# An expert layer's routing in two halves, with rows sent together with their norm and token number, and results scattered to the output

### Which function is being tuned?

```python
x = x + jnp.tanh(g_ffn[1]) * _L1_ffn_ref(_layernorm(x, axis=-1), w_gate, w1, w2)

# _L1_ffn_ref: S = 1792 tokens, E = 8 experts, capacity = S / E = 224
logits = x @ w_gate
gates = jax.nn.softmax(logits, axis=-1)
idx1 = jnp.argmax(gates, axis=-1)
mask1 = jax.nn.one_hot(idx1, E)
locations1 = jnp.cumsum(mask1, axis=0) - mask1
mask1 = mask1 * (locations1 < capacity)
...
h = jax.nn.gelu(jnp.einsum('ecd,edf->ecf', dispatched, w1))
expert_out = jnp.einsum('ecf,efd->ecd', h, w2)
combined = jnp.einsum('sec,ecm->sm', combine_weights, expert_out)
```

### What does the change do?

The residual tile gets four more columns per row: mean, reciprocal deviation, the token's weight and its number. The router's product is turned round (weights stationary, 448 tokens moving) and transposed back, and routing is done in two halves of eight tiles; the scatter of a half starts when its slots are known, and takes residual rows. The whole residual is first stored to the output. SyncE loads the rows back in four quarters from the same block; they are normalised after loading, and transposed a quarter at a time between the experts, whose loop is unrolled. VectorE adds each expert's weighted result to its rows, and GpSimd scatters these to the output by the token number in the row; a number out of bounds (an empty slot) is skipped. The second buffer and the combining block are gone.

```diff
-    k.resid = sb("resid", [TT, NT, D])
+    k.rows_all = sb("rows_all", [TT, NT, ROW])
+    k.resid = k.rows_all[:, :, 0:D]
...
+            sp.dma_start(k.out.rearrange("(t b) s d -> (b s) t d", b=2), k.resid[:, :, :]).then_inc(k.out_kept, 16)
             for par in range(2):
                 load_expert(k, sp, par, par, k.w1_loaded, k.w2_loaded)
+            sp.wait_ge(scattered, 16 * NT)
+            for q in range(GROUPS):
+                sp.dma_start(k.slots[:, 4 * q:4 * q + 4, :], k.dispatch[q * GC:(q + 1) * GC, :].rearrange(
+                    "(t p) d -> p t d", p=TT)).then_inc(k.rows_in[q], 16)
...
             for t in range(NT):
+                if t % HALF_T == 0:
+                    g.wait_ge(indices, t // HALF_T + 1)
                 g.indirect_dma_start(k.dispatch, bass.IndirectOffsetOnAxis(ap=k.put_i[:, t:t + 1], axis=0),
-                                     k.normed[:, t, :], None).then_inc(scattered, 16)
-            g.wait_ge(scattered, 16 * NT)
+                                     k.rows_all[:, t, :], None).then_inc(scattered, 16)
...
-                    last = pe.matmul(k.bank(4, (0, TT), EXPERTS, t * EXPERTS), k.normed_t[:, c, t * TT:(t + 1) * TT],
-                                     k.w_router[:, c, :], start=(c == 0), stop=(c == DK - 1))
+            def wide(g):
+                pe.wait_ge(copied, C0 + DK * (g + 1))
...
+                    last = pe.matmul(wide_bank(g), k.w_router[:, c, :], k.normed_t[:, c, g * GC:(g + 1) * GC],
+                                     start=(c == 0), stop=(c == DK - 1))
+                last.then_inc(wide_full, 1)
+            def back(g):
+                pe.wait_ge(wide_read, g + 1)
+                for t in range(4):
+                    at = (4 * (g % 2) + t) * EXPERTS
+                    last = pe.transpose(logits_bank(g // 2)[:, at:at + EXPERTS],
+                                        k.logits_t[:, g, t * TT:(t + 1) * TT], k.ident[0:EXPERTS, 0:EXPERTS])
...
+            turn(0)
+            turn(1)
+            wide(0)
+            turn(2)
+            wide(1)
+            back(0)
+            turn(3)
+            wide(2)
+            back(1)
+            wide(3)
+            back(2)
             pe.wait_ge(consts, 3)
...
+            count(0)
+            back(3)
+            count(1)
...
+            v.wait_ge(k.out_kept, 16)
+            for h in range(2):
+                route(h)
...
+            turn(0)
+            for e in range(EXPERTS):
...
+                last.then_inc(expert_done, 1)
+                if e in TURN_BEHIND:
+                    turn(TURN_BEHIND[e])
...
+            for t in range(NT):
+                g.wait_ge(mixed, t + 1)
+                g.indirect_dma_start(rows, bass.IndirectOffsetOnAxis(ap=k.slots[:, t, TOKEN_AT:ROW].bitcast(I32),
+                                                                     axis=0),
+                                     k.slots[:, t, 0:D], None, bounds_check=TOK - 1, oob_is_err=False
+                                     ).then_inc(out_done, 16)
...
+                    v.scalar_tensor_tensor(out=k.slots[:, t, 0:D], in0=k.bank(4 + e % 2, (0, TT), D, half * D),
+                                           scalar=k.slots[:, t, WEIGHT_AT:WEIGHT_AT + 1], in1=k.slots[:, t, 0:D],
+                                           op0=ALU.mult, op1=ALU.add).then_inc(mixed, 1)
...
-def moe_combine(k):
```

More of the change, by code:

```diff
@@ L39 @@
 LN_EPS = 1e-5
+ROW, MEAN_AT, RSTD_AT1, WEIGHT_AT, TOKEN_AT = D + 4, D, D + 1, D + 2, D + 3
 HD0 = 16
@@ L2246 @@
 assert CAP == 2 * TT
+NO_TOKEN = 1 << 20
 def moe_memory(k, s):
@@ L2253, in moe_memory @@
     k.ff = [sb(f"ff{n}", [P, FC, CAP]) for n in range(2)]
-    k.back = sb("back", [TT, NT, D])
+    k.slots = sb("slots", [TT, NT, ROW])
     k.w_router = sb("w_router", [P, DK, EXPERTS])
-    k.zeros = sb("zeros", [P, D])
+    k.logits_t = sb("logits_t", [EXPERTS, NT // 4, 4 * TT])
+    k.empty_row = sb("empty_row", [P, ROW])
     k.earlier = sb("earlier", [TT, TT], BF16)
@@ L2287, in moe_route, with turned_bank, wide_bank, logits_bank @@
     nc, i = k.nc, k.i
-    norm = k.norm.start()
-    k.dispatch = nc.dram_tensor("dispatch_scratch", (SLOTS + TOK, D), F32, kind="Internal").ap()
-    k.expert_out = nc.dram_tensor("expert_scratch", (SLOTS, D), F32, kind="Internal").ap()
+    norm = k.norm.start_rows()
+    k.dispatch = nc.dram_tensor("dispatch_scratch", (SLOTS + TOK, ROW), F32, kind="Internal").ap()
     k.w1_loaded, k.w2_loaded = k.sems("m_w1_loaded0", "m_w1_loaded1"), k.sems("m_w2_loaded0", "m_w2_loaded1")
[L2292 to L2295, removed]
+    k.rows_in = k.sems(*(f"m_rows_in{q}" for q in range(4)))
+    k.out_kept, = k.sems("m_out_kept")
+    turned, copied, T0, C0 = norm.turned, norm.copied_a, NT // 4, NT // 4
+    (ld, consts, own_p, emptied, wide_full, wide_read, logits_full, shifted, exp_done, chosen,
+     counted, indices, scattered, vec, casts) = k.sems(*("m0_" + n for n in (
+         "ld", "consts", "own_p", "emptied", "wide_full", "wide_read", "logits_full", "shifted",
+         "exp_done", "chosen", "counted", "indices", "scattered", "vec", "casts")))
+    GROUPS, GC, HALF_T = NT // 4, 4 * TT, NT // 2
+    def turned_bank(g, c):
+        return k.bank(2 * (g % 2) + c, (0, P), GC)
+    def wide_bank(g):
+        return k.bank(4 + g % 2, (0, EXPERTS), GC)
+    def logits_bank(h):
+        return k.bank(6 + h, (0, TT), HALF_T * EXPERTS)
+    def counts_bank(h):
+        return k.bank(h, (0, TT), HALF_T * EXPERTS)
     with nc.Block() as block:
@@ L2309, in _ @@
+            for q in range(GROUPS):
+                sp.dma_start(k.slots[:, 4 * q:4 * q + 4, :], k.dispatch[q * GC:(q + 1) * GC, :].rearrange(
+                    "(t p) d -> p t d", p=TT)).then_inc(k.rows_in[q], 16)
         @block.gpsimd
         def _(g):
-            g.memset(k.zeros[:, :], 0.0).then_inc(consts, 1)
+            g.memset(k.empty_row[:, :], 0.0).then_inc(own_p, 1)
+            g.memset(k.earlier[:, :], 1.0).then_inc(own_p, 1)
+            g.wait_ge(own_p, 2)
+            g.iota(k.empty_row[:, TOKEN_AT:ROW].bitcast(I32), [[0, 1]], base=NO_TOKEN, channel_multiplier=0
+                   ).then_inc(consts, 1)
@@ L2312, in _ @@
             g.memset(k.ones_tt[:, :], 1.0).then_inc(consts, 1)
-            g.memset(k.earlier[:, :], 1.0).then_inc(own_p, 1)
             g.iota(k.expert_i[:, :], [[1, EXPERTS]], base=0, channel_multiplier=0).then_inc(casts, 1)
-            g.iota(k.token_i[:, :], [[TT, NT]], base=SLOTS, channel_multiplier=1).then_inc(casts, 1)
-            g.wait_ge(own_p, 1)
+            g.iota(k.token_i[:, :], [[TT, NT]], base=0, channel_multiplier=1).then_inc(casts, 1)
             g.affine_select(out=k.earlier[:, :], in_=k.earlier[:, :], compare_op=ALU.is_ge, fill=0.0, base=-1,
@@ L2326, in _ @@
-            g.wait_ge(scattered, 16 * NT)
+                                     k.rows_all[:, t, :], None).then_inc(scattered, 16)
         @block.tensor
         def _(pe):
-            norm.tensor(pe)
-            norm.wait_all(pe)
-            pe.wait_ge(ld, 16)
-            for t in range(NT):
-                for c in range(DK):
-                    last = pe.matmul(k.bank(4, (0, TT), EXPERTS, t * EXPERTS), k.normed_t[:, c, t * TT:(t + 1) * TT],
-                                     k.w_router[:, c, :], start=(c == 0), stop=(c == DK - 1))
@@ L2337, in _ @@
-            last.then_inc(logits_full, 1)
-            pe.wait_ge(consts, 3)
[L2340 to L2346, removed]
@@ L2347, in _, with turn @@
-            last.then_inc(counted, 1)
+            def turn(g):
+                if g >= 2:
+                    pe.wait_ge(copied, C0 + DK * (g - 1))
+                for t in range(4 * g, 4 * g + 4):
+                    norm.wait_tiles(pe, t + 1)
+                    for c in range(DK):
+                        last = pe.transpose(turned_bank(g, c)[:, (t % 4) * TT:(t % 4 + 1) * TT],
+                                            k.normed[:, t, c * P:(c + 1) * P], k.ident[0:TT, 0:TT])
+                last.then_inc(turned, 1)
@@ new lines, in wide @@
+            def wide(g):
+                pe.wait_ge(copied, C0 + DK * (g + 1))
+                if g >= 2:
+                    pe.wait_ge(wide_read, g - 1)
+                for c in range(DK):
+                    last = pe.matmul(wide_bank(g), k.w_router[:, c, :], k.normed_t[:, c, g * GC:(g + 1) * GC],
[7 more added lines that the diff above has]
+                                        k.logits_t[:, g, t * TT:(t + 1) * TT], k.ident[0:EXPERTS, 0:EXPERTS])
+                if g % 2 == 1:
+                    last.then_inc(logits_full, 1)
@@ new lines, in count @@
+            def count(h):
+                pe.wait_ge(chosen, h + 1)
+                first = h * HALF_T
+                counts = counts_bank(h)
+                pe.matmul(counts, k.earlier[:, :], k.chosen[:, first:first + HALF_T, :], start=True, stop=False,
+                          skip_group_check=True)
+                for t in range(first + HALF_T - 1):
```

(252 more changed lines are left out.)

21 lines of the change are left out of this document (7 added, 14 removed).

### What did one profiled run look like?

How to read it: one execution, slowest core, us unless ns; L and a number is a source line. 1 busy time by engine, 2 the same in 40 slices (tenths; PEclk the granted TensorE clock), 3 DMA queues, 4 the chain that set the end, 5 groups by cost and what they waited for, 6 DMA issues and landing times. The chain is left out here.

```text
span 3497.0 us, 87994 instructions
## 1 busy us (share of the span) xinstructions
PE 2966.4 (85%) x34164; PEld 2101.3 (60%) x34164; DVE 2307.3 (66%) x3329; ACT 2066.7 (59%) x2759; POOL 1276.8 (37%) x706
## 2 busy tenths in 40 slices
PE   3599999999999999743498989998998999999666
PEld 1266666666666666532346667666776676667555
DVE  6367666666667676588757777766776677777401
ACT  1377777777777777522346666656665666666210
POOL 6122222222232222223305555544554555555111
PEclk9799999999999999966699999999999999999778
DMA  1333333333333333210132111111111111110233
GB/s 36 77 78 79 81 79 78 82 76 75 74 79 80 83 76 82 67 53 0 30 161 83 48 43 43 40 40 47 46 46 47 47 46 47 47 47 15 70 122 127
DMA packets 138151, 225.45 MB, mean 64 GB/s; under 512 B 22391, under 2 KB 98968, under 8 KB 136505
## 3 DMA queue, kind: packets, MB, share of 16 engines
q1 hardware_dynamic: 135257, 215.00, 21.6%
q0 software_dynamic: 2528, 5.12, 0.5%
HBM read 119.59 MB, written 22.21 MB: 41 GB/s over the span
## 5 line engine op out<-in xcount | busy, mean ns | idle before, releaser
L2232 POOL TENSOR_TENSOR probs_lo<-probs,probs_hi 125x896 f16<-125x896 f32 x384 | 734.7, 1913 | 795.1 <-ACT probs_hi L2066 795.1
L2060 ACT ACTIVATE probs<-shifted,mask_bias 125x896 f32<-125x896 f32 x384 | 400.1, 1042 | 540.5 <-DVE shifted L2107 534.5
L1043 DVE TENSOR_REDUCE maxima<-psum 112x1 f32<-112x496 f32 (+1 forms) x1024 | 510.2, 545 | 169.6 <-PE psum L822 165.8
L1967 PE MATMUL psum<-rows_hi,probs_hi 125*128 125x129 f16 x2688 | 486.7, 223 | 18.1 <-POOL probs_lo L2232 11.3
L1147 POOL TENSOR_TENSOR kc<-kc,krs 128x1536 f32<-128x1536 f32 x64 | 220.4, 3443 | 745.8 <-ACT krs L980 745.8
L2107 DVE TENSOR_TENSOR shifted<-psum,shift 125x896 f32<-125x896 f32 x384 | 417.6, 1087 | 110.8 <-PE psum L1952 110.4
L1971 PE MATMUL psum<-rows_hi,probs_lo 125*128 125x129 f16 x2688 | 485.4, 223 | 0.0
L1969 PE MATMUL psum<-rows_lo,probs_hi 125*128 125x128 f16 x2688 | 484.6, 222 | 0.0
L2154 DVE CUSTOM_DVE_ANT_0 masked<-psum,bias_row 128x1500 bf16<-128x1500 f32 x224 | 385.3, 1720 | 146.1 <-PE psum L1924 136.3
L996 ACT ACTIVATE probs<-psum 124x896 f32<-124x896 f32 x384 | 355.2, 925 | 134.4 <-PE psum L808 134.4
L2066 ACT ACTIVATE probs_hi<-shifted,mask_bias 125x896 f16<-125x896 f32 x384 | 394.3, 1027 | 0.0
(11 more groups left out here) (370 smaller groups left out, 5480.2 us busy)
## 6 DMA issues: line engine op xcount, KB each, us to landing
key_stack<-key_hi SPq DMA_DIRECT2D x512, 96.0 KB
key_stack<-key_lo SPq DMA_DIRECT2D x256, 96.0 KB
rows<-in_ctx_dram SPq DMA_DIRECT2D x32, 750.0 KB
bias_row<-bias_scratch SPq DMA_DIRECT2D x32, 750.0 KB, 4.0
rows_raw<-in_ctx_dram SPq DMA_DIRECT2D x96, 248.0 KB
w<-in_L_ffn_w_dram SPq DMA_DIRECT2D x16, 1024.0 KB, 7.8
q_hi_scratch<-q_stage_hi SPq DMA_DIRECT2D x4, 1792.0 KB, 5.7
q_lo_scratch<-q_stage_lo SPq DMA_DIRECT2D x4, 1792.0 KB, 10.2
```

The source lines that it names most:

```text
L1043: last = v.tensor_reduce(k.maxima[:, m, c:c + 1], k.bank(maxima_bank(m, b), (0, TT), hi - lo, lo), AX.X, ALU.max)
L1967: pe.matmul(dst[:, t // 3, at:at + DC + 1], p_hi, rows_hi, start=(j == 0 and t % 3 == 0), stop=False, skip_group_check=True)
L2060: a.activation(k.probs[j % 2][0:CH1, :, :].rearrange("p h c -> p (h c)"), src, ACT.Exp, bias=bias, scale=SCALE1 / (UP * UP)).then_inc(p_do ...
L2232: g.tensor_tensor(k.probs_lo[j % 3][:, :], k.probs[j % 2][0:CH1, :, :].rearrange("p h c -> p (h c)"), k.probs_hi[j % 3][:, :], ALU.subtrac ...
```

### What were the times without the change?

| what | value |
|---|---|
| time, median of 3 (lowest, highest) | 3493.61 us (3493.1, 3496.86) |
| profiled execution, its time and its span | 3498.72 us, 3497.0 us |
| PE busy over the span | 2966.4 us (85%) |
| granted TensorE clock, mean of the span | 0.939 |
| 3280 to 3320 us: PE busy, clock | 20.20 us, 0.56 |
| 3320 to 3360 us: PE busy, clock | 6.00 us, 0.50 |
| 3360 to 3400 us: PE busy, clock | 38.63 us, 1.00 |
| 3400 to 3430 us: PE busy, clock | 30.00 us, 1.00 |
| 3430 to 3460 us: PE busy, clock | 30.00 us, 1.00 |
| 3460 to 3497 us: PE busy, clock | 5.45 us, 0.62 |

### What did the forecast say?

The change was taken to act on a serial tail from about 3281 us, where only the joints between stages can shorten. Savings of 25 + 15 less 5 us gave 35 us, so 3458 us; range 3449 to 3468.

### Did it help?

Run time went down by 1.0%.

| | kernel before | changed kernel |
|---|---|---|
| median (lowest, highest), 4 runs each | 3494.57 us (3493.1, 3496.86) | 3456.69 us (3444.42, 3463.72) |
| ratio of times, 95% interval | | 0.9897 (0.9874 to 0.992) |
| span of the profiled execution | 3497.0 us | 3442.7 us |
| last residual add of the second attention layer starts | 3280.1 us | 3266.97 us |
| from there to the end | 216.9 us | 175.7 us |

The kernel became 37.9 us faster by the medians. The profiled execution of the changed kernel is its quickest run, 54.3 us shorter in span than that of before, which took 3498.72 us and was slower than any of the four timed runs of its kernel. The last two lines split the 54.3 us: 41.2 us were gained behind the second attention layer, where the change acts, and 13.1 us ahead of it, in work that the change all but leaves alone. The second part is taken up in the experiments.

What follows compares the result with a forecast made beforehand.

Steps and rivals of the forecast that it cites:

- End of the kernel: Behind the experts: store, barrier, gather, add and store, 31.4 us, shrink to some 6 us; 25 us saved.
- Reload of the rows in quarters: From the reload's issue to the first expert matmul: a quarter lands in about 3.5 us; about 9.5 of 16.9 us go.
- The barrier behind the scatter: Ahead of the experts: the barrier behind the routing scatter leaves the path, saving 1 us.
- Cost among the experts: Three quarters' transposes between experts, about 2.5 us, and an early first expert at half clock, about 2.5 us; 5 us lost.
- The store of the whole residual to the output: Ahead of routing: the store lies beside the normalising and should land in time; no cost given.
- Routing: Ahead of the experts: halves and partial overlap of product and transposes put the first scatter 4 to 5 us earlier.
- The strongest way to the slower side: First four experts stay at half clock, 13 us more each, ending at 3510 us; slower in all 0.03.

### Why was the prediction right, and where a step was off?

The main cause of the measured outcome is the end of the kernel: 24.5 of the 41.2 us gained behind the second attention layer, where the two profiled executions took 216.9 us and 175.7 us from that layer's last residual add to their ends. Before, a store, a barrier, sixteen gathers, the adds and another store stood behind the last expert, 31.4 us from VectorE's reading of the last result to the end; after, 6.9 us. With all scatters held back until the last expert was added, and nothing else changed, the stretch behind the last add took 23.9 us instead of 6.0: 17.9 us come from hiding fourteen indirect DMAs of 1.25 us each on GpSimd beside the experts' work. The other 6.6 us are what remains when the second buffer with its store, gather and last store is left out; that share is a subtraction and had no run of its own.

The Trainium skill, page "DMA: Bandwidth & Descriptors", section "SWDGE vs HWDGE vs iDMA", says that for a DMA issued from GpSimd a core of that engine computes the descriptors in software. The traces agree with a limit on the engine's side: the scatters follow each other at 1.25 us, 0.94 busy and 0.30 between, whether they go to the buffer or to the output.

Point by point:

- End of the kernel: forecast 25 us saved with about 6 us left; 24.5 saved, 6.9 left. Right.
- Reload of the rows in quarters: forecast 9.5 us less from the reload's issue to the first expert's product; 16.9 us became 7.6, so 9.2. Right: the first quarter landed in 4.2 us instead of the 3.5 assumed, and normalising, transposing and copying it took 3.4 us.
- The barrier behind the scatter: forecast 1 us; the way from first scatter to reload shrank by 1.8. Like the reload, it had no run of its own; both are read from the two traces.
- Cost among the experts: forecast 5 us; 4.8 measured. The first expert's first product, with a granted clock of 0.69 from 3326 to 3336 us, took 8.86 us instead of 6.32 (2.5 us), and an expert with a quarter's transposes behind it is 0.8 us longer than one without, three times.
- The store of the whole residual to the output, which routing waits for, landing in time: right. It was issued at 3269.06 us and landed 13.2 us later, and VectorE's wait ahead of routing ended at 3290.79 us with TensorE, not with a DMA.
- Routing: this term was mis-sized. The prediction gave routing in halves, together with the overlap of product and transposes, 4 to 5 us, and the turned product nothing because it would be "no shorter at the half clock". Measured: 10.5 us. Two things were left out. First, with halves, less work stands ahead of the first half's logits: with the old product kept, at 3.02 us for each group of four tiles, half of its 12.08 us and the transposes of the last group came behind them, and the first scatter came 30.3 us after the last residual add, as early as in the changed kernel (30.9) and 11 us earlier than before (41.4). Second, the turned product did not stay at the lower clock: its first group took 2.62 us, the next ones 1.67, at a mean granted clock of 0.90 from 3282.4 to 3292.5 us, where the product of the kernel before had 0.50 from 3301.7 to 3313.7. At half the clock 1.67 us would be about 3.3, an estimate, so "no shorter" would have held there. With the turned product and undivided routing the first scatter came after 33.6 us. The two overlap, so they can't be added, and both runs keep the overlap of product and transposes, whose share was not measured alone. In the changed kernel all transposes and three of the four product groups still run before the first half's last logits are there; that this is why the two parts together gained no more than the halves alone was not tried.

The terms as measured add up to 41.2 us, not to 35. That the median still came within 1.3 us of the forecast is partly luck: the kernel before ran between 3473 and 3507 us in a later session of 19 runs, with a median 12.8 us lower than in the first, and the changed kernel, which was not timed there, between 3444 and 3464 us in four. So the 41.2 us, from the traces of the same stretch, is the better measure of what the change does, and the 37.9 us of the medians agrees with it within that spread. In the later session the kernel with all scatters held back had a ratio of 0.9946 (0.9922 to 0.997) to the one before; with the 17.9 us of the hiding added, that puts the change at 28 to 45 us, an estimate.

The strongest way to the slower side, experts that stay at the lower clock, did not come about: from 3336 us to the last expert the granted clock was 1.00, and every later first product of an expert took 6.2 us, as before.

### What carries over to other kernels?

When results must be scattered by an engine that needs a fixed time for each indirect DMA, let each piece go as soon as it is finished. While pieces come more slowly than the engine takes them (here 2.5 us of scatters for an expert of about 13 us), all but the last cost next to nothing; work that has to wait for everything, as the gathers before did, pays for all of them in a row. When work is split in halves to start a slow consumer earlier, count everything that no longer stands ahead of the first half, not only the last step. And where a loop's passes have two lengths, compare the stretch that was changed in two traces; differences of a few microseconds drown in the whole time.

### What did the runs show of the hardware?

The loop of the second attention layer, with the same instructions, had passes of about 87 us and of 90 to 93 us. The long ones go with eight or nine instruction packets (0.13 to 0.15 MB) and a stop of TensorE of 3.0 to 4.3 us; the short ones have at most one such packet. A long pass loses 3 to 6 us. This is where most of the run-to-run spread can come from: in this layer the profiles of the two kernels and of four variants had between 7 and 11 stops, 23.6 to 35.3 us in all, and the layer ended the later the more there were, at 3264.97 us with 7, at 3266.97 and 3270.80 us with 9, at 3275.82 and 3276.24 us with 10, and at 3280.10 us with 11. The Trainium skill, page "Runtime: NRT & Kernel Launch", section "Instruction fetch mechanics", says that a taken branch to a page of instructions that isn't held forces a fetch before execution can go on. The long passes agree with that; the short ones show that the jump back to the start of the loop did not force a fetch every time.
